# Hi and lo parts of t stacked on the partitions: deviations and Wx from 3 matmuls instead of 5

**Profiler page.** How to read it: one execution, slowest core, us unless ns; L and a number is a source line. 1 busy time by engine, 2 the same in 40 slices (tenths; PEclk the granted TensorE clock), 3 DMA queues, 4 the chain that set the end, 5 groups by cost and what they waited for, 6 DMA issues and landing times.

```text
span 1244.4 us, 20116 instructions
## 1 busy us (share of the span) xinstructions
PE 1177.2 (95%) x6145; PEld 1112.0 (89%) x6145; DVE 1040.8 (84%) x1372; ACT 703.8 (57%) x1441; POOL 637.4 (51%) x562
## 2 busy tenths in 40 slices
PE   5999999999999999999999999999999997999870
PEld 4999999999999999999999999999999996665540
DVE  5688888888888888888888888888889888998768
ACT  3555666555666555665555555555656553776530
POOL 3455555454545455545454545455545451059991
PEclk9999999999999999999999999999999998999885
DMA  9243444444444444444545454545452327939997
GB/s 144 50 75 70 79 71 76 76 76 75 77 77 77 77 77 77 77 77 77 128 77 124 78 126 80 118 82 117 81 121 56 95 57 248 334 116 367 420 393 307
DMA packets 363183, 156.03 MB, mean 125 GB/s; under 512 B 351712, under 2 KB 352640, under 8 KB 361088
## 3 DMA queue, kind: packets, MB, share of 16 engines
q1 hardware_dynamic: 362016, 154.96, 51.7%
q10 hardware_dynamic: 1120, 0.50, 0.2%
HBM read 78.35 MB, written 77.07 MB: 125 GB/s over the span
## 4 chain that ended last, share of the span: by engine, by line
PE 86%; DVE 4%; POOL 4%; ACT 2%; DMA 2%; issue 1%; SPq 0%; DVEq 0%; ACTq 0%
PE bank L516 68%; PE bank L602 5%; PE bank L539 2%; PE bank L550 2%; PE bank L556 2%; PE bank L549 2%; PE bank L540 2%; PE bank L554 2%; PE bank L555 2%; POOL wxB L798 1%; POOL wxA L798 1%; DVE wxB L995 1%; DMA wxB<-wx_scratch 1%; ACT wxB L719 1%; POOL extra L798 1%
## 5 line engine op out<-in xcount | busy, mean ns | idle before, releaser
L516 PE MATMUL bank<-operands 128*128 128x392 f32 (+2 forms) x4608 | 891.9, 347 | 1.3 <-POOL operands L744 1.3
L516 PEld LDWEIGHTS bank<-operands 128*128 128x128 f32 x4608 | 842.7, 188 | 8.8 <-issue 1.9
L948 DVE RECIPROCAL extra<-extra 128x392 f32<-128x392 f32 x128 | 332.2, 2595 | 106.8 <-ACT extra L694 106.4
L759 POOL TENSOR_TENSOR operands<-extra,operands 128x392 fp32r<-128x392 f32 x128 | 138.8, 1084 | 305.2 <-ACT operands L677 305.2
L666 ACT ACTIVATE work<-bank,extra 64x56 f32<-64x56 f32 (+2 forms) x192 | 110.3, 574 | 164.1 <-PE bank L516 163.6
L759 POOL TENSOR_TENSOR operands<-work,operands 128x392 fp32r<-128x392 f32 x128 | 132.3, 1033 | 114.6 <-DVE operands L913 114.6
L677 ACT ACTIVATE extra<-bank 128x392 f32<-128x392 f32 x128 | 63.6, 497 | 207.6 <-PE bank L550 207.6
L751 POOL TENSOR_TENSOR operands<-work,operands 128x392 fp32r<-128x392 f32 (+1 forms) x128 | 126.6, 989 | 90.4 <-ACT operands L666 88.9
L929 DVE BATCH_NORM_STATS2 extra<-work 128x392 f32 (+1 forms) x128 | 117.2, 916 | 14.1 <-DVE work L922 11.1
L744 POOL TENSOR_TENSOR operands<-work,operands 128x392 fp32r<-128x392 f32 x128 | 120.6, 965 | 12.0 <-ACT operands L650 12.0
L908 DVE SCALAR_TENSOR_TENSOR work<-extra,work 128x392 f32<-128x392 f32 x128 | 106.6, 833 | 13.3 <-DVE extra L901 10.6
(11 more groups left out here) (103 smaller groups left out, 1162.6 us busy)
## 6 DMA issues: line engine op xcount, KB each, us to landing
work<-x SPq DMA_DIRECT2D x64, 392.0 KB, 6.3
t_scratch<-work SPq DMA_DIRECT2D x256, 98.0 KB, 2.4
wx_scratch<-work SPq DMA_DIRECT2D x64, 392.0 KB, 5.8
wxB<-wx_scratch SPq DMA_DIRECT2D x9, 1568.0 KB, 13.2
wxA<-wx_scratch SPq DMA_DIRECT2D x7, 1568.0 KB, 9.1
wxB<-t_scratch SPq DMA_DIRECT2D x14, 784.0 KB, 10.8
wxA<-t_scratch SPq DMA_DIRECT2D x14, 784.0 KB, 9.0
out<-wxB SPq DMA_DIRECT2D x14, 784.0 KB, 7.2
```

Source lines behind the costliest of these rows:

```text
L516: mm = pe.matmul(o[:, a - first:b - first, :], wk[:, n_conv, half, blk, dx, :], src[:, rows, dx:dx + W], start=(n == 0), stop=(n == last))
L759: pool.tensor_tensor(lo[:, n, :], whole[:, n, :], f32(hi[:, n, :]), ALU.subtract).then_inc(signal, 1)
L948: dve.reciprocal(rs_t[:, k % 2, :], sd_t[:, k % 2, :]).then_inc(rs_done, 1)
```

**Starting point.**

- median of 3 runs: 1247.84 us (1246.61 to 1248.05)
- the profiled execution's own time: 1246.26 us
- its span: 1244.4 us
- TensorE busy: 1177.2 us (95%), 6145 matmuls
- VectorE busy: 1040.8 us (84%)
- ScalarE busy: 703.8 us (57%)
- GpSimd busy: 637.4 us (51%)
- mean granted TensorE clock: 0.977 of full speed
- DMA moved: 156.03 MB

**Task.**

```python
x = x + conv_block(group_norm(x))     # two 3x3 convolutions 64 -> 64, each with a batch norm, relu
t = tokens(x)                         # (32, 3136, 64)
t = t + attention(ln(t), k, v)        # every query keeps block 0 alone: its value is one constant per head
                                      # (the kernel adds it to t, see att)
def ln(v, eps=1e-05):                 # over the 64 channels
    m = mean(v, -1); s = var(v, -1)
    return (v - m) / sqrt(s + eps)
def ffn(z, W, V, gamma, beta):
    Wx = z @ W.T                      # z = ln(t)
    Wx = (Wx - mean) * rsqrt(var + eps) * gamma + beta      # mean, var over all tokens
    y = 0; for each token of an image: y = sigmoid(Wx_token + y @ V.T)
out = t + ffn(ln(t), ...)
```

**Modification.** t's high and low parts of the same rows are put one above the other on the partitions, in two tiles: `pair_hl[:, 0]` has the high part of the even rows on partitions 0 to 63 and their low part on 64 to 127, and `pair_hl[:, 1]` the odd rows, with the low part on 0 to 63. Four DMAs a chunk from SBUF to SBUF fill them (`pair_up`). The weights `w_even` and `w_odd` have the centering matrix in one half of the output columns and the centered W in the other, for both halves of the input, so that one matmul gives for the even rows (`psE`) and one for the odd rows (`psO`) the deviations on one half of the partitions and high W times both parts of t on the other. A third (`psL`) is low W times high t. ScalarE copies `psL` to SBUF, squares the deviations of each bank into `sq_f`, and copies them rounded to `sq_hi`; VectorE adds the halves of `psE` and `psO` to the copy (`u_t`), with even and odd rows exchanged on the partitions; the store exchanges them back. GpSimd multiplies `u_t` by 1/sd into `wx_t`. `ps2` has one bank instead of two. The lags of the stages grow: variance from 2 to 3 slots, the product from 3 to 4, one drain slot more.

```diff
-OPERAND_WORDS = 2 * (PAIRS + ODD_PAIRS) * PW + 2 * 2 * 2 * 3 * P + 8 * CN + 4 * P
+OPERAND_WORDS = 2 * (PAIRS + ODD_PAIRS) * PW + 2 * 2 * 2 * 3 * P + 10 * CN + 4 * P
...
-        center = cut_r(P)
+        pair_hl = cut_r(2, CN)
+        w_even, w_odd, wc_lo = cut_r(P), cut_r(P), cut_r(P)
         average = cut_r(P)
-        wc_hi, wc_lo = cut_r(P), cut_r(P)
...
+        u_lo = cut(CN)
...
+        u_t = cut_e(2, CN)
...
-        ps1, ps2, psD, psV, psU, psG = ps[0:2], ps[2:4], ps[4], ps[5], ps[6], ps[7]
+        ps1, ps2, psE, psO, psV, psL, psG = ps[0:2], ps[2], ps[3], ps[4], ps[5], ps[6], ps[7]
...
-        U_LAG, V_LAG, T_LAG, WX_LAG = 2, 2, 1, 3
-        DRAIN = 4
+        MATS = 14
+        T_LAG, D_LAG, V_LAG, WX_LAG = 1, 2, 3, 4
+        ST_LAG = 3
+        DRAIN = 5
...
-                                 wx_t[halves[par], n, :].rearrange("p (l k) -> p l k", l=SEG)).then_inc(wx_out[n], 16)
+                                 wx_t[halves[1 - par], n, :].rearrange("p (l k) -> p l k", l=SEG)).then_inc(wx_out[n], 16)
+
+            def pair_up(it, k):
+
+                g, n = it * SLOTS + k, k % 2
+                sp.wait_ge(t_h, g + 1)
+                need(sp, d_done, g)
+                sp.dma_start(f32(pair_hl[halves[0], 0, :]), f32(t_hi[halves[0], n, :])).then_inc(paired, 16)
+                sp.dma_start(f32(pair_hl[halves[1], 1, :]), f32(t_hi[halves[1], n, :])).then_inc(paired, 16)
+                sp.wait_ge(t_l, g + 1)
+                sp.dma_start(f32(pair_hl[halves[1], 0, :]), f32(t_lo[halves[0], n, :])).then_inc(paired, 16)
+                sp.dma_start(f32(pair_hl[halves[0], 1, :]), f32(t_lo[halves[1], n, :])).then_inc(paired, 16)
...
+                        pair_up(it, k)
...
-                    if began(it, k, U_LAG) and k - U_LAG < SLOTS and (k - U_LAG) % CPI == CPI - 1:
-                        sp.wait_ge(wx_done, g - U_LAG + 1)
-                        late = k < U_LAG
-                        store_wx(it - late, (k - U_LAG) // CPI % UNROLL)
-                    if fetch and k < SLOTS and k % CPI == CPI - 1:
-                        if isinstance(it, int) and it == TURNS // 2 and k < CPI:
+                    if began(it, k, ST_LAG) and k - ST_LAG < SLOTS and (k - ST_LAG) % CPI == CPI - 1:
+                        sp.wait_ge(wx_done, g - ST_LAG + 1)
+                        late = k < ST_LAG
+                        store_wx(it - late, (k - ST_LAG) // CPI % UNROLL)
+                    if fetch and k < SLOTS and k % CPI == 1:
+                        if isinstance(it, int) and it == TURNS // 2 and k == CPI + 1:
...
-                        pe.wait_ge(sq_l, g - 1)
-                        need(pe, sd_done, g - 2)
-                        pe.matmul(psV[:, 0:CN], average, sq_lo[:, k % 2, :], start=True, stop=False)
-                        pe.matmul(psV[:, 0:CN], average, sq_hi[:, k % 2, :], start=False, stop=True).then_inc(v_done, 1)
+                        n = (k - V_LAG) % 2
+                        pe.wait_ge(sq_l, g - V_LAG + 1)
+                        need(pe, sd_done, g - V_LAG)
+                        pe.matmul(psV[:, 0:CN], average, sq_lo[:, n, :], start=True, stop=False)
+                        pe.matmul(psV[:, 0:CN], average, sq_hi[:, n, :], start=False, stop=True).then_inc(v_done, 1)
+                    if began(it, k, D_LAG) and k - D_LAG < SLOTS:
+                        n = (k - D_LAG) % 2
+                        pe.wait_ge(paired, 64 * (g - D_LAG + 1))
+                        need(pe, sq_f_done, g - D_LAG)
+                        need(pe, u_done, g - D_LAG)
+                        pe.matmul(psE[:, 0:CN], w_even, pair_hl[:, 0, :], start=True, stop=True)
+                        pe.matmul(psO[:, 0:CN], w_odd, pair_hl[:, 1, :], start=True, stop=True)
+                        pe.matmul(psL[:, 0:CN], wc_lo, t_hi[:, n, :], start=True, stop=True).then_inc(d_done, 1)
                     if k < SLOTS:
                         pe.wait_ge(h_l, g + 1)
-                        need(pe, s_done, g - 1)
-                        conv(ps2[k % 2], h_hi, h_lo, 1, c * CP, CP, 0).then_inc(c2_done, 1)
-                    if began(it, k, T_LAG) and k - T_LAG < SLOTS:
-                        pe.wait_ge(t_l, g)
-                        need(pe, sq_h, g - 1)
-                        n = (k - T_LAG) % 2
-                        pe.matmul(psD[:, 0:CN], center, t_lo[:, n, :], start=True, stop=False)
-                        pe.matmul(psD[:, 0:CN], center, t_hi[:, n, :], start=False, stop=True).then_inc(d_done, 1)
-                    if began(it, k, U_LAG) and k - U_LAG < SLOTS:
-                        need(pe, wx_done, g - U_LAG)
-                        n = k % 2
-                        pe.matmul(psU[:, 0:CN], wc_lo, t_hi[:, n, :], start=True, stop=False)
-                        pe.matmul(psU[:, 0:CN], wc_hi, t_lo[:, n, :], start=False, stop=False)
-                        pe.matmul(psU[:, 0:CN], wc_hi, t_hi[:, n, :], start=False, stop=True).then_inc(u_done, 1)
+                        need(pe, s_done, g)
+                        conv(ps2, h_hi, h_lo, 1, c * CP, CP, 0).then_inc(c2_done, 1)
...
-                    if began(it, k, 2) and k - 2 < SLOTS:
-                        act.wait_ge(d_done, g - 1)
-                        need(act, sq_l, g - 3)
-                        need(act, v_done, g - 3)
-                        for dst in (sq_f, sq_hi):
-                            i = act.activation(dst[:, k % 2, :], psD[:, 0:CN], ACT.Square)
-                        i.then_inc(sq_h, 1)
...
-                    if began(it, k, 2) and k - 2 < SLOTS:
-                        act.wait_ge(v_done, g - 1)
-                        need(act, rs_done, g - 3)
-                        act.activation(sd_t[:, k % 2, :], psV[:, 0:CN], ACT.Sqrt, bias=eps).then_inc(sd_done, 1)
+                    if began(it, k, V_LAG) and k - V_LAG < SLOTS:
+                        n = (k - V_LAG) % 2
+                        act.wait_ge(v_done, g - V_LAG + 1)
+                        need(act, rs_done, g - V_LAG - 1)
+                        act.activation(sd_t[:, n, :], psV[:, 0:CN], ACT.Sqrt, bias=eps).then_inc(sd_done, 1)
+                    if began(it, k, D_LAG) and k - D_LAG < SLOTS:
+                        n = (k - D_LAG) % 2
+                        act.wait_ge(d_done, g - D_LAG + 1)
+                        need(act, sq_l, g - D_LAG - 1)
+                        need(act, v_done, g - D_LAG - 1)
+                        need(act, u_done, g - D_LAG)
+                        act.activation(u_lo, psL[:, 0:CN], ACT.Copy).then_inc(u_copied, 1)
+                        for half, bank in zip(halves, (psE, psO)):
+                            i = act.activation(sq_f[half, n, :], bank[half, 0:CN], ACT.Square)
+                        i.then_inc(sq_f_done, 1)
+                        act.wait_ge(sq_f_done, g - D_LAG + 1)
+                        act.activation(sq_hi[:, n, :], sq_f[:, n, :], ACT.Copy).then_inc(sq_h, 1)
...
-                    pool.wait_ge(v_done if lo is sq_lo else u_done, g - 1)
+                    pool.wait_ge(v_done if lo is sq_lo else d_done, g - 1)
...
-                    if began(it, k, V_LAG) and k - V_LAG < SLOTS:
-                        split(sq_lo, sq_f, sq_hi, sq_h, g - V_LAG, k % 2, sq_l)
+                    if began(it, k, WX_LAG) and k - WX_LAG < SLOTS:
+                        n, cc, j = (k - WX_LAG) % 2, (k - WX_LAG) % CPI, (k - WX_LAG) // CPI
+                        pool.wait_ge(rs_done, g - WX_LAG + 1)
+                        pool.wait_ge(u_done, g - WX_LAG + 1)
+                        if cc == 0:
+                            need(pool, wx_out[j % 2], (it * UNROLL + j - j % 2) * 16)
+                            need(pool, wxs_done, g - WX_LAG - CPI)
+                        pool.tensor_tensor(wx_part(j, cc), u_t[:, n, :].rearrange("p (i m l) -> p i m l", i=CP, l=SEG),
+                                           rs_t[:, n, :].rearrange("p (i m l) -> p i m l", i=CP, l=SEG),
+                                           ALU.mult).then_inc(wx_done, 1)
                     if began(it, k, T_LAG) and k - T_LAG < SLOTS:
                         split(t_lo, t_t, t_hi, t_h, g - T_LAG, (k - T_LAG) % 2, t_l)
-                    if k >= SLOTS:
-                        continue
-                    if c >= 2 and (nxt := next_image(it, k, last)):
+                    if k < SLOTS and c >= 2 and (nxt := next_image(it, k, last)):
                         for j in (2 * c - 4, 2 * c - 3):
                             prepare(nxt[0], j)
-                    if k + 1 < SLOTS or not last:
+                    if k < SLOTS and (k + 1 < SLOTS or not last):
                         split_h(it, k + 1)
+                    if began(it, k, D_LAG) and k - D_LAG < SLOTS:
+                        split(sq_lo, sq_f, sq_hi, sq_h, g - D_LAG, (k - D_LAG) % 2, sq_l)
...
-            for dst, src in ((wc_hi, psU[:, 0:P]), (center, center_f), (average, average_f)):
-                dve.tensor_copy(dst, src).then_inc(s_mats, 1)
```

(61 more changed lines are left out.)

**Estimate beforehand.** The prediction took TensorE as the bound, busy for all of the steady stretch: 1247.84 us, minus 47 for removed matmuls, plus 6 for short waits and late transfers, plus 4 at the handover, about 1211 us, range 1200 to 1236.

**Outcome.** Run time went up by 2.9%.

The changed kernel takes 1284.08 us (median, 1281.67 to 1285.54) against 1247.94 us of the kernel before on the same chip: 1.0291 times as long, 95% interval 1.0278 to 1.0304. It is 36 us slower, where 37 us less were forecast. The profiled execution took 1283.58 us, its span is 1281.8 us.

What follows compares the result with a forecast made beforehand.

Steps and rivals of the forecast that it cites:

- Two matmuls a chunk less: TensorE, steady stretch: two of 43 matmuls a chunk removed, 0.36 us a chunk, 47 us over 128 chunks, all on the path.
- VectorE at 6.9 us, ScalarE 5.8, GpSimd 5.1 a chunk: Other engines' work a chunk after the change, from 6.7, 4.6 and 4.0 us before.
- All fits into 7.52 us, but tightly: Chunk pace: all engines' work fits the new 7.52 us; GpSimd's split of the squares lands about 0.5 us before its matmuls.
- The worst case: GpSimd and VectorE contend in SBUF, the chain overruns its slot, TensorE waits 0.5 us every chunk: +64 us, near 1269; slower 0.09.
- The copies are ready 2.5 us ahead of their matmuls: Four copies between partitions a chunk, ready about 2.5 us before the matmuls need them, one slot later.
- late transfers behind a large load: Transfers late when a large load is ahead in the queue; 6 us allowed in all, together with short TensorE waits.
- 4 us more at the handover: Last chunk's chain, 12.6 us from s pass to statistics, gains a transfer, a copy and a slower route: about 4 us.

**Why the prediction was wrong.**

The forecast was 1211 us (1200 to 1236) with TensorE as the bound, and the change took 1284.08 us instead of 1247.94. **The main cause: VectorE comes late in the slots where the group statistics of the next images lie, and TensorE waits for it.** A slot is one chunk's turn in the fixed order of each engine; the statistics come once in eight slots (two images). With the statistics passes of the next images moved by one slot out of the crowded ones, and nothing else changed, the kernel took 1249.0 us, 35 us less. With VectorE's two half adds cut to 8 of 392 columns and all waits kept, it took 1225.4 us, 58.7 us less.

On average VectorE gained only 0.2 us a chunk: two half adds of a bank (1.13 us) for one product (0.92 us). In the fullest slot, that of the group deviations and coefficients, its busy time grew from 7.5 to 9.2 us. About 1.4 us of that are passes over two columns that took 0.90, 0.94 and twice 0.50 us, instead of 0.54, 0.49 and twice 0.23 in the kernel before, as they ran beside passes of GpSimd. With VectorE's reciprocal put ahead of its half adds, and nothing else changed, three of these four passes took 0.22 and 0.23 us, the fullest slot had 7.9 us of work, and the kernel took 1252.0 us, 32 us less. That GpSimd's new product is what put them side by side is argued from the rows; no run moved the product alone.

The second cause is the four copies between partitions, which arrive too late in two chunks of eight: without them 1257.2 us, 26.9 us less.

- *Two matmuls a chunk less, 0.182 us each, 47 us in all.* Right: in the kernel with the half adds cut short, the pace was 940 us / (5067 matmuls / 41.25) = 7.65 us, not far from the forecast 7.52.
- *VectorE at 6.9 us, ScalarE 5.8, GpSimd 5.1 a chunk.* Right as averages: 7.0, 5.6 and 4.8 measured; a half add took 0.564 us, 0.539 was assumed.
- *"All fits into 7.52 us, but tightly."* This is the step that failed. It compared an average over 8 chunks with the slot. VectorE has a statistics pass (2.2 us) in the first slot of an image pair and again in the seventh, and the group deviations and coefficients from the second slot on. There, from one pass over the second convolution's result to the next, it was busy for 9.6 us with next to no pause. In the four successive slots from the seventh on VectorE has 31.8 us of work in the changed kernel, where four slots of 7.52 us are 30.1; in the kernel before it was 29.6 of 31.6, with the statistics moved 28.9, with the reciprocal ahead 30.0, with the short adds 27.6. In the kernel before no weight load waited for any of it; in the changed one 48.4 us of idle weight loads from 60 to 1000 us have to do with VectorE or with what runs late behind it, all but 0.9 us of them in three slots of eight.
- *The worst case: GpSimd and VectorE slow each other, and the split of the squares comes late for the variance matmuls in every chunk.* The first half is seen, in the passes over two columns, but once in eight slots. The second isn't: from 60 to 1000 us no weight load waited for that split. The time of that rival (1269 us) was nearer than the forecast; its path was another.
- *The copies are ready 2.5 us ahead of their matmuls.* So it was in two chunks of eight; in four more they landed 0.3 to 1.4 us ahead, 5.8 to 6.1 us behind t. That is what the queue takes by the trace: 1.33 us to issue the store of t, about 0.6 us for each of the four copies, and 2.2 us until one has landed, 5.9 us in all. In the other two chunks the store of t begins within 1.8 us of the issue of the store of Wx or the load of x and took 2.8 and 2.9 us to issue, and the last copy landed 7.3 and 8.8 us behind t. 24.5 of the 25.4 us of waits are there. The forecast had named this case, late transfers behind a large load, and allowed 6 us for it and all short waits together.
- *4 us more at the handover.* 9 us. The store of t right behind a store of Wx took 3.94 us to issue instead of 1.33, the copies behind it held up the last chunk's matmuls by 3.9 us, and the rest is the longer way to the statistics.
- *One bank instead of two for the second convolution* was not counted at all. In the kernel before, one bank cost nothing (1.0003, 0.9993 to 1.0012). In the changed kernel a second bank, with the two waits that sharing it needs, gave back 10.6 us: it hides part of VectorE's lateness.

The parts don't add up to the 73 us between forecast and time: 58.7, 35, 32, 26.9 and 10.6 us overlap, as each makes room that the others use as well. The kernel with the statistics moved and that with the reciprocal ahead of the adds both come back to about the time of before; neither beats it, and what keeps them from 1211 us is in their traces mainly the wait for the copies (27.8 and 26.9 us). The two remedies were not run together, nor with another way for the copies.

**What to carry to other kernels.**

An engine that is "6.9 of 7.5 us" by the average must be added up slot by slot where its work is uneven: take the fullest run of slots between two passes that the bounding engine waits for, with the pieces that come only now and then. Work put behind a wait for another engine and ahead of a long pass delays everything in that engine's order, and it changes which passes of two engines meet. So before the work is cut, try its place: here the statistics passes moved by one slot were worth 35 us and one swap 32 us, with the same arithmetic. Copies that share a queue with stores cost their issue time in a row, so count issue, queue and landing, and not the bytes; and look at which transfer stands right ahead of them in each slot.

**What the runs showed of the hardware.**

- **Small VectorE passes wait for GpSimd.** A tensor_tensor over 2 columns with both inputs in SBUF took 0.90 us at 622.50 and ended at 623.40, when GpSimd's pass of 622.39 ended (623.38); the next, at 623.43, took 0.94 us and ended with GpSimd's next (623.32 + 1.03 us). In the kernel with the reciprocal ahead of the adds the second of them ran at 608.18 us, between two passes of GpSimd, and took 0.16 us. The Trainium skill, page "SBUF — State Buffer", section "Who interferes with whom", says that a VectorE instruction with two SBUF inputs contends with a GpSimd instruction that reads SBUF and that the loser is fully blocked; these rows agree: the passes end with GpSimd's to 0.02 us. By the same rule a pass that reads a bank and one SBUF tensor should be left alone, and the half adds held 0.564 us in both orders.
- **Half the partitions is no less time.** A pass over 64 x 392 took 0.564 us on VectorE (the s pass over 128 x 392, which also reads a bank: 0.531) and 0.492 us on ScalarE (the bank copy over 128 x 392: 0.500).
- **The issue of a DMA can stall behind a large one.** From 60 to 1000 us the two stores of t of a chunk, 98 KB each, took 1.28 to 1.74 us to issue together in 83 of the 84 chunks where they began 1.85 us or more behind the issue of a store or load of 2 x 392 KB on the same queue. Of the 31 that began sooner, 29 took 1.96 to 3.44 us. That the queue was full is a guess; the trace shows only the order and the times.
